# Pairing groups 10 and 11, and the preparation of the summed weights moved to earlier steps

**Trace summary.** How to read it: one execution, slowest core, us unless ns; L and a number is a source line. 1 busy time by engine, 2 the same in 40 slices (tenths; PEclk the granted TensorE clock), 3 DMA queues, 4 the chain that set the end, 5 groups by cost and what they waited for, 6 DMA issues and landing times.

```text
span 371.5 us, 6540 instructions
## 1 busy us (share of the span) xinstructions
PE 366.8 (99%) x1931; PEld 193.2 (52%) x1931; DVE 311.1 (84%) x618; ACT 274.5 (74%) x492; POOL 200.8 (54%) x280
## 2 busy tenths in 40 slices
PE   8999999999999999999999999999999999999996
PEld 6444454555555554555455555545555554555555
DVE  3799799978898888889888888988888888888786
ACT  2656877658878888887888788788878878776641
POOL 2228711554666657566765756676575667643110
PEclk9999999999999999999999999999999999999999
DMA  7363456497774948587575768758577755537554
GB/s 221 143 208 77 114 117 131 110 179 146 193 149 103 174 89 198 120 205 129 119 151 107 195 119 205 122 133 149 106 194 116 164 120 122 109 76 165 76 116 141
DMA packets 128843, 52.10 MB, mean 140 GB/s; under 512 B 120296, under 2 KB 124200, under 8 KB 128808
## 3 DMA queue, kind: packets, MB, share of 16 engines
q1 hardware_dynamic: 128520, 51.43, 63.6%
q10 hardware_dynamic: 288, 0.26, 0.2%
HBM read 13.60 MB, written 8.52 MB: 60 GB/s over the span
## 4 chain that ended last, share of the span: by engine, by line
PE 97%; DVE 2%; issue 0%; DVEq 0%
PE ps_y L1324 14%; PE ps_gate L1191 13%; PE ps_gate L1192 13%; PE ps_gate L1193 13%; PE ps_val L1191 7%; PE ps_val L1192 7%; PE ps_val L1193 7%; PE ps_gate L1179 3%; PE ps_gate L1182 3%; PE ps_gate L1184 3%; PE ps_val L1182 3%; PE ps_val L1184 3%; PE ps_val L1179 3%; PE ps_val L1172 1%; PE ps_gate L1172 1%; PE ps_gate L1141 1%
## 5 line engine op out<-in xcount | busy, mean ns | idle before, releaser
L940 DVE TENSOR_REDUCE tmax<-act_h 128x1 f32<-128x1024 f32 x63 | 76.4, 1213 | 0.9
L489 POOL TENSOR_TENSOR act_h<-val_b,gel 128x512 f32<-128x512 f32 x50 | 63.5, 1270 | 14.5 <-issue 9.5
L660 ACT ACTIVATE q_grid<-act_h,trec 128x1024 f16<-128x1024 f32 x60 | 68.3, 1139 | 3.3 <-DVE trec L949 3.3
L1324 PE MATMUL ps_y<-dw_q,qT 128*128 128x256 bf16 x488 | 62.8, 273 | 0.0
L480 POOL TENSOR_TENSOR sums_hl<-sums,sums_hl 128x512 f16<-128x512 f32 x25 | 28.9, 1158 | 61.5 <-ACT sums_hl L618 61.5
L1324 PEld LDWEIGHTS ps_y<-dw_q,qT 128*128 128x128 f16 x488 | 47.7, 98 | 17.7
L922 DVE TENSOR_TENSOR val_b<-ps_gate,cross 128x512 f32<-128x512 f32 x50 | 34.6, 692 | 26.3 <-PE ps_gate L1193 26.3
L652 ACT ACTIVATE gel<-ps_gate,comp 128x512 f32<-128x512 f32 x50 | 34.4, 687 | 5.9
L914 DVE TENSOR_TENSOR ps_val<-ps_gate,cross 128x512 f32<-128x512 f32 x50 | 35.0, 700 | 3.7 <-PE ps_gate L1193 0.8
L1191 PE MATMUL ps_gate<-wt_hi,sumsT 128*128 128x512 f16 x100 | 37.9, 379 | 0.0
L1192 PE MATMUL ps_gate<-wt_lo,sumsT 128*128 128x512 f16 x100 | 37.9, 379 | 0.0
(11 more groups left out here) (179 smaller groups left out, 833.6 us busy)
## 6 DMA issues: line engine op xcount, KB each, us to landing
x_sb<-x SPq DMA_DIRECT2D x15, 512.0 KB, 4.7
out<-y_out SPq DMA_DIRECT2D x15, 512.0 KB, 3.5
scale_tok<-scale_dram SPq DMA_DIRECT2D x15, 128.0 KB
w_in<-up_wT SPq DMA_DIRECT2D x3, 512.0 KB, 8.4
dw<-down_wT SPq DMA_DIRECT2D x1, 1024.0 KB, 5.8
qT<-q_grid SPq DMA_TRANSPOSE x63, 3.2
w_in<-up_wT SPq DMA_DIRECT2D x2, 256.0 KB, 4.2
out<-y_out SPq DMA_DIRECT2D x4, 128.0 KB, 2.3
```

What stands on the lines that cost most here:

```text
L489: nc.gpsimd.tensor_tensor(act_h[:, g % HA, j, :], val_b[:, p % 2, :], gel[:, 2 + p % 2, :], ALU.mult)\
L660: nc.scalar.activation(q_grid[:, g % 2, :], act_h[:, g % HA, :, :].rearrange("p j c -> p (j c)"), ACT.Copy, scale=trec[:, g % 2:g % 2 + 1] ...
L940: nc.vector.tensor_reduce(tmax[:, i:i + 1], act_h[:, g % HA, :, :], AX.XY, ALU.max, apply_absolute_value=True).then_inc(tmax_ready, 1)
L1324: ins = nc.tensor.matmul(y_bank(g)[:, 0:D], qT[:, g % QS, f, :], dw_q[:, f, :], start=(f == 0), stop=(f == NF - 1))
```

**Timings so far.**

- time, median of 3 runs: 372.84 us (372.2 to 373.4)
- the profiled execution's own time: 373.33 us
- its span: 371.5 us
- TensorE busy: 366.8 us (99%)
- VectorE busy: 311.1 us (84%)
- ScalarE busy: 274.5 us (74%)
- GpSimd busy: 200.8 us (54%)
- granted clock of TensorE: 1.00 in every slice
- chain that ended last: TensorE 97%, VectorE 2%

**Computes.**

```python
scale = cond @ norm_w.T + 1.0
ms = jnp.mean(x * x, axis=-1, keepdims=True)
h = x * (scale[:, None, :] * jax.lax.rsqrt(ms + EPS))
u = h @ up_w.T
val, gate = jnp.split(u, 2, axis=-1)
h = val * jax.nn.gelu(gate, approximate=False)
hq = act_quant(h)        # 127 / max|h| of a token, rounded
wq = weight_quant(down_w)  # rounded to -1, 0, 1 times the mean
y = hq @ wq.T
return y + x
```

**Modification.** The pairs start at group 10 (`W0`), so that there are 26 of them and not 25. With 20 early units the number of units before the pairs is no longer a multiple of three, so the bank of a late unit is worked out by `at(u)`. The lag of the down products falls from 5 to 4 groups at step 9 and not 10. The low parts of the first weight sums (j = 0) move from behind the combines of steps 5 and 6 to in front of those of steps 4 and 5, the joint blocks from step 7 to 6, and the low parts for j = 1 from steps 9 and 10 to 7 and 8. The squares of tiles 3 and 4 and the reciprocal roots of tile 3 come earlier.

```diff
-    W0, W1 = 12, 62
+    W0, W1 = 10, 62
...
-        behind = 5 if g < 10 else 4 if g < W1 else 3 if g < G else 0
+        behind = 5 if g < 9 else 4 if g < W1 else 3 if g < G else 0
...
+    def at(u):
+
+        return u % US if u < NJ * W0 else (u - NJ * W0) % US
...
-                if n == (0 if paired(g) else 2) and t + 2 < NT:
+                if (g == W0 or n == (0 if paired(g) else 2)) and t + 2 < NT:
                     load_scale(t + 2)
...
             def next_rms(g):
-                if g % NG == 1 and g // NG + 1 < NT:
-                    rms_of(g // NG + 1)
+                if g in (5, 7):
+                    rms_of((g - 1) // 2)
...
-            rms_of(W0 // NG + 1)
...
             def squares(t, n):
-                if 2 <= t < NT:
+                if NG * t + n < W0 + 8:
...
-                if g % NG < 2:
-                    squares(g // NG + 1, 2 * (g % NG))
-                elif g + 2 >= W0:
-                    squares(W0 // NG + 1, 2 * (g + 2 - W0))
+                if g >= 4:
+                    squares(g // 2, 2 * (g % 2))
+                if g + 2 >= W0:
                     sums_high(g + 2 - W0)
...
                 if p == 0:
-                    one_square(g // NG + 2, 0)
+                    one_square(g // NG + 2, g % NG)
...
                 quantise_step(g)
                 sum_downed(g)
+                if g in (4, 5):
+                    weight_sum_low(0, (GATE, VAL)[g - 4])
                 combine(g, 0)
                 if g == 5:
                     ternary_down_weights()
-                    weight_sum_low(0, GATE)
                 if g == 6:
-                    weight_sum_low(0, VAL)
-                if g == 7:
                     joint_weights()
-                if g in (9, 10):
-                    weight_sum_low(1, (GATE, VAL)[g - 9])
+                if g in (7, 8):
+                    weight_sum_low(1, (GATE, VAL)[g - 7])
```

More of the change, by code:

```diff
@@ L178, in cond_bitlinear_ffn @@
         u_last = unit(G - 1, NJ - 1)
-        last_bank = {G - 3: ps_val[unit(G - 1, 0) % US], G - 2: ps_gate[unit(G - 1, 1) % US]}
+        last_bank = {G - 3: ps_val[at(unit(G - 1, 0))], G - 2: ps_gate[at(unit(G - 1, 1))]}
         def y_bank(g):
@@ L596, in gelu @@
                 if NJ * W0 <= u < NJ * W0 + US:
-                    if u % US == 2:
+                    if at(u) == 2:
                         act.wait_ge(h_b_ready, NPH - 1)
                     else:
-                        act.wait_ge(h_a_ready, NPH - 1 + u % US)
+                        act.wait_ge(h_a_ready, NPH - 1 + at(u))
                 elif u >= US:
@@ L604, in gelu @@
                 act.wait_ge(gate_ready, u + 1)
-                nc.scalar.activation(gel[:, u % US, :], ps_gate[u % US][:, :], ACT.Gelu, scale=scale)\
+                nc.scalar.activation(gel[:, at(u), :], ps_gate[at(u)][:, :], ACT.Gelu, scale=scale)\
                     .then_inc(gelu_ready, 1)
@@ L671, in last_take @@
                 nc.scalar.copy(qT_last[:, 0:NF // NJ, :].rearrange("p f t -> p (f t)").bitcast(int16),
-                               ps_gate[(u_last + 1) % US][:, :].bitcast(int16)[:, 0:CW]).then_inc(last_qT[0], 1)
+                               ps_gate[at(u_last + 1)][:, :].bitcast(int16)[:, 0:CW]).then_inc(last_qT[0], 1)
             for n in range(F32G):
@@ L906, in combine @@
                 dve.wait_ge(val_ready, u + 1)
-                nc.vector.scalar_tensor_tensor(act_h[:, g % HA, j, :], ps_val[u % US][:, :], scale, gel[:, u % US, :],
+                nc.vector.scalar_tensor_tensor(act_h[:, g % HA, j, :], ps_val[at(u)][:, :], scale, gel[:, at(u), :],
                                                ALU.mult, ALU.mult).then_inc(h_ready, 1)
@@ L994, in last_part @@
                 dve.wait_ge(last_half, i + 1)
-                nc.vector.scalar_tensor_tensor(act_h[:, (G - 1) % HA, NJ - 1, lo:hi], ps_val[(u + i) % US][:, 0:hi - lo],
-                                               comp[:, NJ - 1, VAL:VAL + 1], gel[:, u % US, lo:hi], ALU.mult, ALU.mult)\
+                nc.vector.scalar_tensor_tensor(act_h[:, (G - 1) % HA, NJ - 1, lo:hi], ps_val[at(u + i)][:, 0:hi - lo],
+                                               comp[:, NJ - 1, VAL:VAL + 1], gel[:, at(u), lo:hi], ALU.mult, ALU.mult)\
                     .then_inc(last_h, 1)
@@ L1018, in last_group @@
                 nc.vector.tensor_copy(qT_last[:, NF // NJ:NF, :].rearrange("p f t -> p (f t)").bitcast(int16),
-                                      ps_gate[(u_last + 2) % US][:, :].bitcast(int16)[:, 0:CW]).then_inc(last_qT[1], 1)
+                                      ps_gate[at(u_last + 2)][:, :].bitcast(int16)[:, 0:CW]).then_inc(last_qT[1], 1)
                 sum_y(g - 3)
@@ L1253, in half @@
                 if NJ * W0 <= u < NJ * W0 + US:
-                    n = u % US
+                    n = at(u)
                     if s == GATE:
@@ L1272, in half @@
                 if s == GATE:
-                    into(ps_gate[u % US], g, j, s).then_inc(gate_ready, 1)
+                    into(ps_gate[at(u)], g, j, s).then_inc(gate_ready, 1)
                 else:
-                    into(ps_val[u % US], g, j, s).then_inc(val_ready, 1)
+                    into(ps_val[at(u)], g, j, s).then_inc(val_ready, 1)
             def last_val():
@@ L1284, in last_val @@
                     pe.wait_ge(h_ready, before(u + i))
-                    bank = ps_val[(u + i) % US]
+                    bank = ps_val[at(u + i)]
                     parts = [(left[:, p, k, :], w, k) for p, w in ((0, w_hi), (0, w_lo), (1, w_hi)) for k in range(KD)]
@@ L1296, in last_turn @@
                     pe.wait_ge(q_half, j + 1)
-                    bank = ps_gate[(u_last + 1 + j) % US][:, :].bitcast(fp16)
+                    bank = ps_gate[at(u_last + 1 + j)][:, :].bitcast(fp16)
                     for f in range(NF // NJ):
```

**Outcome.** The edit cost 0.55% of the run time.

The changed kernel takes 374.77 us (median of 4 runs, 374.51 to 375.13) against 372.52 us for the kernel before, run beside it (median of 4, 372.13 to 373.4). The ratio is 1.0055 with a 95% interval of 1.0036 to 1.0073: 2.05 us slower by the ratio (0.0055 x 372.52), with an interval of 1.3 to 2.7 us. The profiled execution took 375.13 us with a span of 373.3 us, 1.8 us longer than the span before. TensorE's clock was 1.00 throughout.

A forecast was written before the change was run, and what follows sets the result against it. The prediction took TensorE, busy for 99% of the span, to bound the kernel. It summed 372.84 - 1.30 saved + 1.20 for the hole in phase 0 = 372.7 us, with a range of 371.8 to 373.8 us.

The forecast's parts named there:

- The saving, 1.30 us: Groups 10 and 11 become one pair: two groups cost 12.10 us, two phases 10.80 us, so 1.30 us less.
- The low parts moved to steps 4 and 5 fall into idle time: Steps 4 and 5: the two low-part operations moved there, 1.27 us each, fall into idle time of VectorE.
- VectorE comes to the pairs without the room that it had: Before the pairs: VectorE loses its 1.30 us of idle time and comes straight from its fullest stretch.
- The sum of group 3 stands behind the first cross addition and holds up phase 0: Phase 0: its down product waits for a sum taken behind the first cross addition, a hole of at least 0.53 us.
- floor of 0.53 us: Phase 0: least hole, from the old down product's start at 83.80 to a sum's end at 84.33.
- With VectorE late by an allowance, the hole in phase 0 (the first half of the first pair) grows to 1.0 to 1.7 us: Phase 0: if group 9's work on VectorE runs late, the hole becomes 1.0 to 1.7 us; 1.2 us taken.
- The strongest way to the other side: Phase 0: VectorE over 2 us late, TensorE waits about 2.6 us, 374.1 us; slower by over 0.3% had chance 0.12.
- The allowance for a late VectorE: Group 9: gelu, combine and token scale run 0.5 to 1.2 us late, as the full VectorE suggests.

The follow-up runs named there:

- the two reorderings: The changed kernel with the sums of groups 2 and 3 taken earlier and both gelus of group 9 ahead of the second pair's high parts: 372.73 us against 372.89, ratio 0.9994.
- the run without holes: The changed kernel with sums and gelus earlier, two low-part operations off VectorE, the first pair's transposes issued earlier: 371.39 us against 372.89, ratio 0.9963.

**Why the prediction was wrong.**

The change made the kernel 2.05 us slower (ratio 1.0055, 1.0036 to 1.0073). The main cause is 3.34 us of waiting on TensorE around the first pair, against 1.30 us of matmul work saved. It comes from the pairs starting straight behind the fullest steps, with VectorE and ScalarE late with group 9, the last single group: with two of VectorE's low-part operations (1.28 us each) left out, 2.24 us of the 3.34 came back. With those two left out, two output sums and the last two gelus moved forward and the first pair's transposes issued earlier, the holes were gone, and the same pairing took 371.39 us against 372.89, ratio 0.9963. No run kept all of the work and came out faster than the kernel before beyond its interval: the two reorderings alone gave 372.73 against 372.89, ratio 0.9994 (0.9980 to 1.0007).

- *The saving, 1.30 us.* Right. With no hole left (and the two low-part operations left out) the kernel came out 1.4 us below the one before, with an interval of 0.9 to 1.9 us.
- *The low parts moved to steps 4 and 5 fall into idle time.* Right as to the end: with the preparation moved alone, and the pairs still from group 12, the time was 372.93 against 373.0 us. But the one at step 4 took 2.29 us and not 1.27.
- *VectorE comes to the pairs without the room that it had.* Right. It had waited 1.30 us for the matmuls; now its last combine began 1.15 us after the first pair's first product. Leaving two low-part operations off this full list gives 2.24 us back, but their earlier place alone does not make it late: with only the preparation moved, the first combine of step 8 came 0.26 us later against TensorE than in the kernel before, and with the whole change 1.72 us. The rest came with the first pair's blocks and the earlier squares and reciprocal roots, which no run separates.
- *The sum of group 3 stands behind the first cross addition and holds up phase 0.* Right: this wait was there, 1.57 us by the timeline. Its floor of 0.53 us was read from two views, the product at 83.80 in the chain and the sum's end at 84.33 in the timeline; by the timeline alone, where the product begins at 83.63 (below), it is 0.70 us.

```profile
83.63 1.04 PE L1324 MATMUL ps_y<-dw_q,qT 128*128 128x256 bf16 x8
```

- *With VectorE late by an allowance, the hole in phase 0 (the first half of the first pair) grows to 1.0 to 1.7 us; 1.2 us taken.* This is the step that failed: the term for the waiting was mis-sized. The holes measured 3.34 us. Three parts of it can be told:
  - The doubled down product of step 9 wants the sum of group 2, which stands behind the token scale (the maximum of a group's row) of the same step. The prediction named that the doubled step moved ahead of the pair, but looked for its price in phase 0 alone. This wait was 1.28 us in the trace (1.45 from start to start) and came first.
  - ScalarE's list was not read. It idled 1.32 and 1.38 us for the second pair's blocks and sums, with the finished gate of group 9 behind them; with the two gelus moved to the front 1.10 us of holes went away. The first idle time was VectorE's lateness passed on: with the two low-part operations left out it was 0.17 us, and the second still 1.39.
  - The allowance for a late VectorE, "0.5 to 1.2 us", was a guess from how full it looked and not a walk down the two lists. With the sums and the gelus both moved forward, 1.25 us was still lost, and TensorE's waits there were for the first pair's transposes, which stand in the queue behind that of group 6's row.
- *The strongest way to the other side: TensorE waits about 2.6 us, 374.1 us.* Its condition, VectorE over 2 us late at the first cross addition, came true: the addition began 6.72 us after step 9's down product, against 4.14 us in the run without holes. But only about half of the wait fell in phase 0 and the rest in step 9, and the sum was 3.34 us and not 2.6. This was priced as the far case. The time of 374.77 us lies 1 us above the range that was given.

The links do not add up: moving the two sums forward returned 0.88 us, moving the two gelus 1.10, leaving out the two low-part operations 2.24, which together exceed the hole. The two reorderings do nearly add up (2.09 us together, 1.98 by their parts); the work left out overlaps with them. Some links stand right behind another, so mending one uncovers the next. With the sums earlier, TensorE's two waits for sums became four shorter waits for a gelu, a copy, a transpose and a cross addition.

The Trainium skill, "PSUM — Partial Sum Buffer", section "Engine vs sequencer instructions", says that the queues of ScalarE, VectorE and GpSimd are strictly first in, first out. The trace agrees: the gelu of group 9 began at 68.73, right behind the rounding of the second pair, although its gate was done by about 63 us.

The Trainium skill, "Perfetto Trace Analysis", section "Optimizing Scalar/DVE Operations", notes that these engines can cause bubbles on others without being saturated. The trace agrees: VectorE is busy 84% of the span before and after, and the loss is all in one stretch of 10 us.

**What to carry to other kernels.**

When a cheaper form of the work is made to start earlier, the steps just ahead of it lose their slack, and what was spread over them, one-off preparation and the first inputs of the new form, lands on the join. Price the join by walking each engine's list through it, one instruction after another, and every wait of the critical engine in it, including those of a step that is doubled there. A wait on the last link of a late list is not cured at that link: moving the two sums returned 0.88 of 3.34 us.

**What the runs showed of the hardware.**

A low-part operation of 128x1024 on VectorE takes 1.27 to 1.29 us, but the one moved to step 4 took 2.29 us in the changed kernel, and 2.28 us where it was moved alone. It began at 37.92 us, while GpSimd was forming the weight sums; GpSimd's operation that began at 39.21 us took 2.13 us, where the same line took 1.33 us at 32.91. Timelines of GpSimd and VectorE, kernel after:

```profile
32.91 1.33 POOL L509 TENSOR_TENSOR w_in<-w_in 128x512 f32<-128x512 f32 x1
...
37.53 1.60 POOL L507 TENSOR_TENSOR w_in<-w_in 128x512 f32<-128x512 f32 x1
39.21 2.13 POOL L509 TENSOR_TENSOR w_in<-w_in 128x512 f32<-128x512 f32 x1
```

```profile
37.92 2.29 DVE L820 SCALAR_TENSOR_TENSOR wt_lo<-w_in,recip,wt_hi 128x1024 f16<-128x1024 f32 x1
```

So each of the two took about a microsecond longer than elsewhere (1.0 and 0.8 us) where they overlapped. TensorE had no wait in these steps. The Trainium skill, "Perfetto Trace Analysis", section "Optimizing Scalar/DVE Operations", says that the two engines share an SBUF read port; the durations agree with that, but no run here separates the port from another cause of the overlap.
